# A graph network of four layers on one core: gate logits on TensorE, edge counts on ScalarE, layer 0's sums in three pieces, layer 2's gates streamed

### What is the reference?

```python
h = relu(layernorm(x)); x = x + gelu(ln(gcn(h, weight, W, b)) * gamma + beta)   # layer 0: weighted, normalised by degree
h = relu(layernorm(x)); x = x + gcn(h, 1, W, b) + h @ W_lin + b_lin             # layer 1
h = relu(layernorm(x))                                                          # layer 2
gate = sigmoid(edge_attr_16 @ W_edge + b_edge)[:, 0]          # one number for each edge
xp = h @ W_node.T + b_node
summed = segment_sum(gate[:, None] * xp[dst], src)            # back along the edges
x = x + summed / max(count(src), 1)[:, None]
h = relu(layernorm(x))                                                          # layer 3 (the program's l = 3 and l = 4)
h = relu(mean_of_neighbours(h) @ w1_l + b1 + h @ w1_r)
x = x + mean_of_neighbours(h) @ w2_l + b2 + h @ w2_r
```

### Which lines change?

Gate logits: GpSimd's and most of VectorE's products with `W_edge` go. VectorE does the first 206 of 806 columns; for the rest TensorE turns eight edges' attributes at a time (128 columns), ScalarE evicts, and a product with a block-diagonal copy of `W_edge` gives the logits. ScalarE does 12 of the 31 counts with Sign. GpSimd's queue fetches the bias rows. Layer 0's `sum_pair` comes in three pieces, after batches 1, 2 and 3. Layer 2 turns the gates as before, in units of eight planes, but the node rows are the loaded weights and the turned gates stream, 512 columns at a time; the sums arrive turned, so that the projection takes them directly; VectorE adds the gates up on the side, and the node bias is added outside the matmul.

```diff
-CHUNKS = ((0, 202), (202, 404), (404, 605), (605, 806))
-POOL_CHUNKS = (1, 3)
+CHUNKS = ((0, 206), (206, 430), (430, 622), (622, 806))
+EIGHT = 8
+TURNS = [(c, lo + 4 * EIGHT * g, min(4, (hi - lo) // EIGHT - 4 * g)) for c, (lo, hi) in enumerate(CHUNKS) if c
+         for g in range(-(-(hi - lo) // (4 * EIGHT)))]
+SIGNS = 12
+UNITS = [HI_GROUPS[u:u + 2] for u in range(0, len(HI_GROUPS), 2)]
 # SyncE, behind the loads of the attributes
+            for c in range(EIGHT):
+                sp.dma_start(wedge_col[c * EDGE_F:(c + 1) * EDGE_F, :], wedge).then_inc(wedge_in, 16)
...
 # SyncE, layer 2
-                    sp.wait_ge(gate_turned, N_GROUPS * (o - GATE_RING + 1))
+                    sp.wait_ge(gate_turned, N_UNITS * (o - GATE_RING + 1))
+                    sp.wait_ge(gates_added, o - GATE_RING + 1)
 # GpSimd
-            for n, c in enumerate(POOL_CHUNKS):
-                lo, hi = CHUNKS[c]
-                pool.wait_ge(attrs_in[c], 16 * 3)
-                pool.tensor_tensor(attr[:, lo:hi, :], attr[:, lo:hi, :],
-                                   wedge_b[:, :].unsqueeze(1).to_broadcast([P, hi - lo, EDGE_F]), ALU.mult).then_inc(attr_scaled, 1)
+            for n, ap in enumerate((b0, b1, b3, b4, gamma, beta, blin, bnode)):
+                pool.dma_start(bias[:, n, :], ap.rearrange("(a n) -> a n", a=1).to_broadcast([P, F])).then_inc(bias_in, 16)
 # ScalarE, behind the loads of the weights (the seven bias rows no longer among them)
+            act.wait_ge(rel_made, 1)
+            for i in range(SIGNS):
...
+                act.activation(sign_junk[i % len(sign_junk)], rel, ACT.Sign, scale=2.0, bias=sign_at[:, i:i + 1],
+                               accum_out=signs[:, i:i + 1]).then_inc(signs_made, 1)
...
+            act.wait_ge(gate_sum, 1)
+            act.activation(gate[:, slice(*CHUNKS[0])], third[:, slice(*CHUNKS[0])], ACT.Sigmoid, bias=bedge_b[:, 0:1]).then_inc(gates, 1)
+            for g, (c, at, n) in enumerate(TURNS):
+                act.wait_ge(attr_turned, g + 1)
...
+                act.copy(attr_t[:, g % 3, 0:n * P], attr_turn[g % 2][:, 0:n * P]).then_inc(attr_evicted, 1)
+                if c >= 2 and g == TURNS_TO[c - 1]:
+                    take_logits(c - 1)
+            take_logits(len(CHUNKS) - 1)
 # VectorE
-            for r in range(SPAN):
+            for r in range(SPAN - SIGNS):
...
+            dve.wait_ge(wedge_in, 16 * EIGHT)
+            dve.tensor_scalar(wedge_blocks, wedge_at[:, 0, :], wedge_col[:, 0:1], None, ALU.mult).then_inc(blocks_ready, 1)
+            dve.wait_ge(signs_made, SIGNS)
+            link(dve.tensor_scalar(below[:, SPAN - SIGNS:SPAN], signs[:, :], -0.5, 0.5 * C, ALU.mult, ALU.add))
...
+            lo, hi = CHUNKS[0]      # behind at_lo and scatter_made, ahead of the fields of src
+            dve.wait_ge(attrs_in[0], 16 * 3)
+            link(dve.tensor_tensor(attr[:, lo:hi, :], attr[:, lo:hi, :],
+                                   wedge_b[:, :].unsqueeze(1).to_broadcast([P, hi - lo, EDGE_F]), ALU.mult))
+            dve.tensor_reduce(third[:, lo:hi], attr[:, lo:hi, :], AX.X, ALU.add).then_inc(gate_sum, 1)
...
+            for c, chunk in enumerate(CHUNKS):
+                dve.wait_ge(gates, c + 1)
+                ins = split3(gate, 3, third, slice(*chunk))
+            ins.then_inc(staged, 1)
 # TensorE, preparation
+            pe.wait_ge(blocks_ready, 1)
+            for g in range(len(TURNS)):
+                turn_attrs(g)          # up to 4 transposes
+                if g:
+                    weigh_attrs(g - 1)  # up to 4 matmuls of 8 columns
+                if g + 1 == TURNS_TO[1]:
+                    pe.wait_ge(scatter_made, 1)
+                    for r in range(SPAN):
+                        ins = pe.matmul(pair[:, 0, 0:T], at_lo[:, r, :], at_hi[:, r, :], start=(r == 0), stop=(r == SPAN - 1))
+                    ins.then_inc(starts_summed, 1)
 # TensorE, layer 0
+            PIECES = ((0, 9), (9, 17), (17, HIS))
...
-                if b == 0 and k >= 2:
-                    sum_pair(k - 1)
-                if b == 2 and k >= 2:
-                    project_pair(k - 1)
+                if b == 0 and k >= 2:
+                    project_pair(k - 2)
+                if b >= 1 and k >= 1:
+                    sum_pair(k - 1, b - 1)
 # TensorE, layer 2
-                        for c in range(n):
-                            hi = h + c
-                            at = hi % PER_BANK * (F + 1)
-                            ins = pe.matmul(pair[:, hi // PER_BANK, at:at + F + 1], turned_g[0:width(o), g % 4, c * P:(c + 1) * P],
-                                            TH[0:width(o), o, F - 1:2 * F], start=(o == 0 and hi % PER_BANK == 0),
-                                            stop=(o == T - 1), skip_group_check=True)
+                        for side, (h, n) in enumerate(groups):
+                            ins = pe.matmul(pair[side * F:(side + 1) * F, u % N_UNITS, 0:n * P], H[0:width(o), o, :],
+                                            turned_g[0:width(o), u % 3, side, 0:n * P], start=(o == 0), stop=(o == T - 1),
+                                            skip_group_check=True)
 # VectorE, layer 2 (before: every second eviction of a turned group)
+                    for o in range(T):
+                        here = gate_in[:, o % GATE_RING, 0:width(o), :]
...
+                            link(dve.tensor_tensor(gate_part[:, :, :], gate_part[:, :, :], here[:, half:P, :], ALU.add))
...
+                        dve.tensor_tensor(gate_part[:, 0:rest, :], gate_part[:, 0:rest, :], here[:, 0:rest, :], ALU.add)\
+                           .then_inc(gates_added, 1)
```

More of the change, by code:

```diff
@@ L16 @@
 LOADS = ((0, 112), (112, P - 1))
-CHUNKS = ((0, 202), (202, 404), (404, 605), (605, 806))
-POOL_CHUNKS = (1, 3)
-assert CHUNKS[-1][1] == C
+CHUNKS = ((0, 206), (206, 430), (430, 622), (622, 806))
+EIGHT = 8
+assert CHUNKS[-1][1] == C and all((hi - lo) % EIGHT == 0 for lo, hi in CHUNKS[1:])
+TURNS = [(c, lo + 4 * EIGHT * g, min(4, (hi - lo) // EIGHT - 4 * g)) for c, (lo, hi) in enumerate(CHUNKS) if c
+         for g in range(-(-(hi - lo) // (4 * EIGHT)))]
+TURNS_TO = [sum(x[0] <= c for x in TURNS) for c in range(len(CHUNKS))]
+SIGNS = 12
 WORDS = 6
@@ L94, in gnn @@
         w_in, gate, third = [onehot[:, n * C:(n + 1) * C] for n in range(3, 6)]
-        rel, *junk = [onehot[:, 6 * C + n * C // 2:6 * C + (n + 1) * C // 2].bitcast(bf16) for n in range(9)]
+        rel, *both = [onehot[:, 6 * C + n * C // 2:6 * C + (n + 1) * C // 2].bitcast(bf16) for n in range(9)]
+        junk, sign_junk = both[:6], both[6:]
         TH = onehot[:, 0:T * 2 * F].rearrange("p (t f) -> p t f", t=T)
@@ L171, in gnn @@
         proj = [pair[:, 4, :], pair[:, 5, :]]
-        turning = [pair[:, 4, :], pair[:, 5, :], sums[:, :]]
+        attr_turn = [pair[:, 2, :], pair[:, 3, :]]
+        logits = [None, pair[:, 4, :], pair[:, 5, :], pair[:, 1, :]]
+        turning = [[pair[:, 4, :], pair[:, 5, :]], [sums[:, :], planes[:, :, :].rearrange("p f j -> p (f j)").bitcast(f32)]]
         cleared = sem("cleared")
@@ L188, in gnn @@
         starts_ready = sem("starts_ready")
-        attr_scaled = sem("attr_scaled")
+        rel_made = sem("rel_made")
+        signs_made = sem("signs_made")
+        wedge_in = sem("wedge_in")
+        blocks_ready = sem("blocks_ready")
+        attr_turned = sem("attr_turned")
+        attr_evicted = sem("attr_evicted")
+        logits_done = sem("logits_done")
         gate_sum = sem("gate_sum")
@@ L540, in root, with take_logits @@
                 act.activation(to, of, ACT.Sqrt).then_inc(sqrt_out, 1)
-            act.wait_ge(wn_turned, 1)
[L543 to L547, removed]
+            def take_logits(c):
+                lo, hi = CHUNKS[c]
+                act.wait_ge(logits_done, TURNS_TO[c])
+                act.activation(gate[:, lo:hi], logits[c][:, 0:hi - lo], ACT.Sigmoid, bias=bedge_b[:, 0:1]).then_inc(gates, 1)
+            act.wait_ge(small_in, 32)
+            act.wait_ge(gate_sum, 1)
+            act.activation(gate[:, slice(*CHUNKS[0])], third[:, slice(*CHUNKS[0])], ACT.Sigmoid, bias=bedge_b[:, 0:1]).then_inc(gates, 1)
+            for g, (c, at, n) in enumerate(TURNS):
+                act.wait_ge(attr_turned, g + 1)
+                if g >= 3:
+                    act.wait_ge(logits_done, g - 2)
+                act.copy(attr_t[:, g % 3, 0:n * P], attr_turn[g % 2][:, 0:n * P]).then_inc(attr_evicted, 1)
+                if c >= 2 and g == TURNS_TO[c - 1]:
+                    take_logits(c - 1)
+            take_logits(len(CHUNKS) - 1)
+            act.wait_ge(wn_turned, 1)
+            act.copy(WS[:, 2, :], sums[:, 0:F]).then_inc(wn_ready, 1)
             squares()
@@ L603, in _ @@
                 elif l == 2:
[L604 to L610, removed]
+                    for u in range(T * N_UNITS):
+                        o, groups = u // N_UNITS, UNITS[u % N_UNITS]
+                        act.wait_ge(gate_turned, u + 1)
```

(128 more changed lines are left out.)

119 lines of the change are left out of this document (59 added, 60 removed).

### Where does the old version spend its time?

One profiled execution on the slowest core, in us unless ns is written; L12 is line 12 of the kernel. 1 busy time (PEld: TensorE's weight loads), 2 busy tenths in 40 slices (PEclk: granted clock), 3 DMA queues, 4 the chain that ended last, 5 costly groups with the idle time before them and its releaser, 6 DMA issues.

```text
span 1052.2 us, 31756 instructions
## 1 busy us (share of the span) xinstructions
PE 745.7 (71%) x14344; PEld 687.3 (65%) x14344; DVE 650.1 (62%) x1016; ACT 378.8 (36%) x1064; POOL 53.6 (5%) x37
## 2 busy tenths in 40 slices
PE   0130155777777777877734776799999998599797
PEld 0130144666666666656634776799999997599797
DVE  6999698977678787778658998322222224512313
ACT  0101274677666876766722001222222221201101
POOL 0500660000000000000000000000000000000000
PEclk9999976989887888898866998899999995599899
DMA  9701482334335353335452885355555700198491
GB/s 210 181 0 59 150 276 99 143 144 152 136 144 190 145 191 143 145 144 190 167 203 78 289 301 221 109 204 188 188 199 209 280 28 0 64 377 323 152 401 54
DMA packets 53220, 180.92 MB, mean 172 GB/s; under 512 B 12460, under 2 KB 25004, under 8 KB 49372
## 3 DMA queue, kind: packets, MB, share of 16 engines
q1 hardware_dynamic: 46324, 172.78, 45.2%
q0 software_dynamic: 1600, 4.92, 1.6%
q10 hardware_dynamic: 5160, 1.19, 0.7%
HBM read 113.94 MB, written 64.93 MB: 170 GB/s over the span
## 4 chain that ended last, share of the span: by engine, by line
PE 52%; DVE 33%; ACT 7%; issue 6%; DMA 2%; POOL 0%; SPq 0%; POOLq 0%; ACTq 0%; DVEq 0%
PE pair L1086 13%; PE pair L1062 11%; PE sums L1015 8%; PE pair L998 7%; DVE onehot L776 5%; PE pair L1075 5%; DVE onehot L773 4%; DVE onehot L696 3%; PE sums L1075 3%; PE pair L1119 2%; DVE sent_rows L866 2%; DVE sent_rows L863 2%; ACT sent_rows L576 2%; ACT dense_rows L577 2%; ACT dense_rows L579 2%
## 5 line engine op out<-in xcount | busy, mean ns | idle before, releaser
L998 PE MATMUL pair<-onehot 64*128 64x52 bf16 (+1 forms) x9375 | 200.7, 198 | 100.2 <-issue 51.3
L998 PEld LDWEIGHTS pair<-onehot 64*128 64x128 bf16 x9375 | 178.8, 101 | 123.0 <-issue 63.7
L1062 PE MATMUL pair<-onehot,windows 128*128 128x192 bf16 (+1 forms) x1875 | 168.8, 253 | 62.4 <-DVE onehot L894 48.8
L1062 PEld LDWEIGHTS pair<-onehot,windows 128*128 128x128 bf16 (+1 forms) x1875 | 165.0, 149 | 66.2 <-DVE onehot L894 49.3
L576 ACT CAST sent_rows<-pair 128x250 bf16<-128x250 f32 (+2 forms) x298 | 152.2, 511 | 124.4 <-PE pair L998 123.9
L1086 PE MATMUL pair<-onehot,sent_rows 128*128 128x65 f32 (+1 forms) x1250 | 162.7, 272 | 0.0
L577 ACT COPY dense_rows<-pair 128x250 f32<-128x250 f32 (+2 forms) x298 | 161.3, 542 | 0.0
L1086 PEld LDWEIGHTS pair<-onehot,sent_rows 128*128 128x128 f32 (+1 forms) x1250 | 157.8, 197 | 1.2 <-issue 0.9
L579 ACT COPY dense_rows<-pair 128x250 f32<-128x250 f32 (+2 forms) x298 | 157.8, 530 | 0.0
L776 DVE TENSOR_TENSOR onehot<-onehot,fld 128x832 bf16<-128x832 bf16 (+2 forms) x300 | 153.7, 580 | 0.0
L773 DVE TENSOR_TENSOR onehot<-fld,iota_b 128x4096 bf16<-128x4096 bf16 (+2 forms) x50 | 113.4, 2268 | 0.0
(11 more groups left out here) (145 smaller groups left out, 655.9 us busy)
## 6 DMA issues: line engine op xcount, KB each, us to landing
windows<-count_table SPq DMA_DIRECT2D x72, 800.0 KB, 6.3
gate_table<-dense_rows SPq DMA_DIRECT2D x48, 800.0 KB, 4.7
dense_rows<-gate_table SPq DMA_DIRECT2D x24, 1600.0 KB, 6.8
count_table<-sent_rows SPq DMA_DIRECT2D x48, 400.0 KB, 2.5
dense_rows<-in_edge_attr SPq DMA_DIRECT2D x2, 1414.0 KB
dense_rows<-in_edge_attr SPq DMA_DIRECT2D x2, 1407.0 KB
edge_table<-windows SPq DMA_DIRECT2D x1, 2418.0 KB, 7.2
windows<-count_table SPq DMA_DIRECT2D x3, 331.2 KB, 5.2
```

The lines of the kernel that those rows point to most:

```text
L998: ins = pe.matmul(pair[:, 2 * (g % 3) + half, col:col + (hi - lo) * COLS], oh_lo[rows, i % 2, at + c, :], made[rows, i % 2, at + c, lo:hi, ...
L1062: ins = pe.matmul(acc[m % 2][0:width(o), 0:3 * F], cnt_in[:, m % RING, 0:width(o), t], parts[:, t, :, :].rearrange("p x f -> p (x f)"), st ...
```

### How fast was the old version?

| what | value |
|---|---|
| median of three runs | 1050.08 us (1046.11 to 1054.94) |
| the profiled execution, its own time | 1053.93 us |
| its span in the profile | 1052.2 us |
| preparation, to the issue of the edge table's write | 100.9 us |
| layer 0's pairs, with the gather and the first batches ahead of them | 116 to 533 us |
| one pair in the middle (335 to 367 us): busy PE, VectorE, ScalarE | 24.7, 23.0, 22.4 us |
| VectorE's waits for the builds on TensorE, 239 to 461 us | 42.0 us in 14 waits |
| layer 2, from its first turned block to its last product | 663 to 876 us |
| PE, VectorE, ScalarE, GpSimd over the span | 71%, 62%, 36%, 5% |

### What did the forecast say?

Three stages each have their own limit: layer 2 TensorE, layer 0 sums stopping builds, preparation the late weight column and TensorE's groups. 1050 - 68 - 24 + 13 = 971 us, range 940 to 1004.

### Did it help?

Faster: a run takes 4.0% less time than it did.

The changed kernel took 1011.22 us (median of 4 runs, 1007.28 to 1015.37) against 1052.51 us (median of 4) before: a ratio of 0.960, 95% interval 0.951 to 0.969. It is faster, by 41 us where 79 were forecast, and outside the range. The profiled execution took 1015.37 us, its span is 1013.8 us. Medians here take in every execution; leaving out those over 1.5% above their kernel's fastest moves the kernel with the logits put back from 985.1 to 981.6 us, and no other by more than 0.8 us.

A forecast was written before the change was run, and what follows sets the result against it.

The forecast's parts named there:

- Layer 2 was said to gain 68 us: Layer 2: streaming gates past node-row weights cuts 208 us to 145; with the turns behind it dropped, 68 us gained.
- bound by TensorE: Layer 2 before: groups of four transposes and eight products start 1.33 us apart; 25 tiles of 6.25 groups make 208 us.
- the price of a unit of eight planes: Layer 2: transposes 0.8 to 0.9 us plus four 512-column products 0.9, about 1.75 us where two groups took 2.66.
- 7 us of that had been allowed for: Layer 2: 138 us if 1.6 MB a tile (290 GB/s) keeps arriving; the forecast said 145.
- The end of the layer: Behind layer 2: the turns there are dropped, which is counted within the 68 us gain.
- Layer 0 was said to gain 24 us: Layer 0: about 2.5 us a pair over eleven pairs, less 4 us of a longer tail.
- The mechanism: Layer 0: sums stop the builds for 5.4 to 7.3 us at a stretch; in thirds they fit between builds.
- The preparation was said to lose 13 us: Preparation up to the edge table: 13 us taken as lost; table leaves near 105 us, or near 130, against 100.9.
- Every link of the chain: Preparation: column behind attributes (44.4 us), masks wait, no eviction before near 62 us, then 19 groups and 13.4 us scatter.
- the 105 us reckoned at full clock: Preparation: with 19 groups of 1.33 us and a 13.4 us scatter, the edge table leaves near 105 us.
- The half-clock case: Preparation: scatter instructions ran at 216 ns, as at half clock; if the groups do too, the table leaves near 130 us.
- Its slow case: Whole kernel: half-clock or starved streaming (layer 2 230 us), layer 0 gains nothing, preparation loses 30: 1095 us; slower chance 0.02.

### Why was the prediction right in direction and wrong in size?

The change made the kernel faster, 1011.2 us against 1052.5. The main cause is layer 2: with its old form alone put back the kernel took 1057.0 us, so streaming the turned gates past the node rows brings 46 to 48 us. Layer 0's sums in pieces bring 16 to 21 us (1027.7 us with one stretch). The gate logits on TensorE cost 24 to 30 us (985.1 us with the logits put back, or 981.6 as the median of its three shorter executions). Each is given by two references, as the kernel before took 1047.9 to 1052.5 us in different sets: as differences to the changed kernel the three add up to 36 us, as differences of gains over the kernel before to 44, and 41 were measured.

**Layer 2 was said to gain 68 us, and its stretch gained 45.** That it is bound by TensorE was right. A tile takes 7.00 us, and still 7.00 with its loads cut to a quarter, so the loads did not hold it. The failed step is the price of a unit of eight planes: the prediction took 0.8 to 0.9 us for eight turns and 0.9 for four products, 1.75 together, and 5.5 us a tile. Measured are 1.10 and 1.01, or 2.11 together. The old trace already had four turns at 0.49 us start to start (741.36 to 741.85), so eight at 0.98. And a tile has 25 planes, three units and one lone plane. The lone plane was counted as an eighth of a unit, 0.22 us; its turn and its short products take 0.67. Three units at 0.36 too little and 0.45 for the lone plane are 1.5 us a tile, 38 us in 25 tiles; 7 us of that had been allowed for. The end of the layer gave 10 us back, from the last product to the next layer norm (20.9 us before, 10.4 after), 5 more than forecast. From the first turn to the last product the layer took 214.7 us before and 180.2 after, where 208 and 145 had been reckoned: a gain of 35 us instead of 63.

**Layer 0 was said to gain 24 us.** The traces show 25.8 us for the stretch, which looks like a hit and is in part luck, as the pieces alone are worth 16 to 21 us. The mechanism was right: the builds are no longer stopped for 5.4 us and more, VectorE's waits for them went from 42.0 us over seven pairs to 9.8, and came back to 41.0 with the sums in one stretch. A pair went from 31.6 to 29.0 us. The rest goes with a higher granted clock, 0.94 against 0.86, which was not forecast; no run separates it. Gelu and layer 1, which the change does not shorten, took 3.6 us more at a lower granted clock in the stream (0.89 against 0.94).

**The preparation was said to lose 13 us; it lost 30.** Every link of the chain was named: the weight column queues behind the attributes, the scatter masks wait for it, ScalarE evicts nothing before the first chunk's sums, and TensorE then has 19 groups and the scatter. Two sizes were off. The column came at 53.3 us, not soon after 44.4, so that ScalarE's first eviction came at 68.8 us instead of 62; with the column loaded ahead of the attributes the kernel took 996.0 us, so this wait alone costs some 11 to 15 us. And the groups ran at 2.45 us each, as at 1.2 GHz, not at layer 2's 1.33: 19 times 1.12 is 21 us. The failed step is this pace: with both, the 105 us reckoned at full clock become 133, and 130.5 were measured. The prediction had seen that the scatter ran at half clock before, worked out 130 us for that case, and then took a value between the two cases. A middle of two states is a time that neither has. The half-clock case was the likelier, since the nearest row in place and in kind, the scatter, was at half clock from its first to its last instruction. The Trainium skill, TensorE: Matmul & The Clock Gate, "What's actually happening", says that the slow clock is the default and that activity releases it. The traces show the default here, and release in layer 2, where the granted clock went from 0.55 (670.4 to 676 us) to 1.00; in the preparation they differ from the second half, as TensorE worked there for 58 us without a gap and stayed slow.

**The range** reached only 33 us above the forecast. With 23 us missing in layer 2 and 17 in the preparation it could not hold. Its slow case, given as 1095 us, is 1097 by its own terms (1050 and 22 more for layer 2, 5 less for its turns, 30 for the preparation).

### What carries over to other kernels?

Work moved to an idle engine joins that engine's order: write down what each of its new instructions waits for, in program order, before counting what the old engine saves. An operand of 64 bytes that was queued behind 6.6 MB cost this kernel 11 to 15 us: load small operands that work waits for ahead of the large ones. And where a stage could run at either of two clocks, forecast one of them, by the nearest rows of the same kind, and leave the other for the range.

### What was not expected of the hardware?

- The profile's granted clock cannot be read before its first change. In the changed kernel's preparation it says 1.00 while f32 turns take 0.22 us each, near twice the 0.12 of the old layer 2 at 1.00. In the kernel with products of 64 columns the same pace stands beside 0.50, once the clock has changed at all. In a first stretch go by the mean of a known instruction.
- TensorE busy without a gap for 58 us (69.4 to 127.3), with turns of 128 columns and products of 8, stayed at the slow pace throughout. All five traces of kernels with these products show the same 58 us.
- Taking work from VectorE brought it into GpSimd's way. With the logits put back, VectorE was ready for the scatter 6 us earlier than in the kernel before (42.1 against 48.3 us), and lost it again, as a second operation of 1.95 us now took 8.59 beside GpSimd's product. Both of these operations waited for the end of the product beside them, and a product that began just behind a 4.28 us operation of VectorE took 11.11 us instead of 7.00.
- A wait for a load can be the engine that frees the buffer. VectorE's waits for gates stayed when the loads shrank to a quarter.
